# A two-layer decoder on eight cores: who copies the turned maxima of the cross attentions, and where the small work around them stands

## The chip, the cores and the metric

The program runs on the 8 cores of one Trainium2 chip. Each core computes one batch element from start to end and exchanges nothing with the others. The metric is the device time of the slowest core in microseconds. The engines are named TensorE (PE in rows, PEld for its weight loads), VectorE (DVE), ScalarE (ACT), GpSimd (POOL) and SyncE (SP, which issues loads and stores).

## The reference, cut to what matters

Six pre-norm blocks follow each other, each added to the residual `x` of 256 tokens by 128 features:

```python
x = x + L0_attn(ln(x))          # causal attention, differences of softmaxes      "a0"
x = x + L0_xattn(ln(x), ctx)    # cross attention, scores clipped at 10000        "c0"
x = x + L0_ffn(ln(x))           # weights binarized: w + (alpha*sign(w) - w), gelu "f1"
x = x + L1_attn(ln(x))          # attention of hyperbolic points, sqrt, cosh, sinh "a1"
x = x + L1_xattn(ln(x), ctx)    # cross attention and an MLP with relu            "c1"
x = x + L1_ffn(ln(x))           # swiglu on integer weights                       "f2"

def cross(query, key_value):    # both cross attentions: 16 heads of 8, 256 queries, 512 keys
    q = query @ Wq + bq; k = key_value @ Wk + bk; v = key_value @ Wv + bv
    attn = softmax(einsum('bhqd,bhkd->bhqk', q, k) * scale)
    return einsum('bhqk,bhkd->bqhd', attn, v)
```

Only L0_xattn clips its scores, and replaces the whole attention where one of them is not a number. The kernel proves from sums of squares that neither can happen (the "flag"); if the proof fails, a slow path runs.

## The kernel before, in words

Each engine has one queue of instructions in program order; semaphores order the engines against each other.

A cross attention (`c0`, `c1`) takes its 16 heads in 8 units of two. For each unit TensorE computes four score tiles of 128 queries by 512 keys ("fills", L583, into PSUM banks 4 and 5 in turn). VectorE reduces each to a row maximum (L1353). When a unit's four maxima are there, GpSimd splits them into three bf16 parts (`split_pair_max`, L392 to L398), TensorE turns query parts and maxima parts onto the partitions ("max_turn", L699, bank 7), and ScalarE copies the result into the query stack `qc` (L1098, "maxima"). Now the scores less their maximum come out of one product: a "step" is one head (L610, four products of 256 columns), ScalarE takes its exponential (L1107), and TensorE multiplies by the values (L647, "products", a group of four heads into one bank). A group's result is evacuated by ScalarE (L1125), turned (L753, "out_turn") and divided by its sum on VectorE (L1369, L1383, "normalise"). The first step of each unit, the even one, needs the unit's copy in `qc`; the odd one doesn't.

`pe_order`, `dve_order` and `act_order` write each engine's order down by keys: a fill has its number as key, the other items keys computed from it (`step_key`, `turn_key`, `product_steps`), and the sorted list is the queue. `lead` is how many fills a unit's steps stand behind its last fill.

Around this, in `c0` only, stands the flag. TensorE multiplies 54 pieces of the inputs with themselves, and one weight (`grams_pe`, L876): 8 in the tail of `a0`, 47 between the query's projection and its turns. ScalarE copies the sums (L1052), VectorE reduces them to bounds (`flag_dve`, L1560 to L1569), TensorE sums over the partitions (`flag_sums_pe`, L883, behind step 13), VectorE gives the verdict (`verdict_dve`, L1573 to L1577, behind the second normalisation), and every engine loads it and branches.

Two more helpers matter. `binary_weights` makes the binarized weights of `f1` on GpSimd in four pieces of three operations. Warm-up products whose result nobody reads (L469, L682) keep TensorE busy. The hyperbolic attention (`a1`) turns its stacks in four groups (`turns_a1`, L836), with VectorE's copies between two of them (L1513, L1516), and its `exp_map` needs a square root, an exponential and a square root from ScalarE (`hyper_out_act`, L1167), each with its table.

## Time and profile before

| | us |
|---|---|
| median of 3 runs | 221.37 (221.06 to 221.81) |
| the profiled execution | 221.13 |
| its span, core 7 (slowest; others 216.8 to 218.7) | 219.3 |
| TensorE, matmul / weight load busy | 178.6 / 103.5 |
| ScalarE busy | 131.3 |
| VectorE busy | 119.1 |
| GpSimd busy | 80.8 |

The page's busy times are averages over stages with different limits. On core 7 the stages lie as follows: `a0` to about 61 us, `c0` from there to 109, a branch, `f1` from about 118, `a1` from about 128 to 160, `c1` to 208, `f2` to the end. No transfers are in flight during the steps of the two cross attentions (the page's DMA slices are 0 there).

In rows of a timeline the columns are start in us, length in us, engine, line, operation, output and inputs, shapes, count, and in brackets how long the engine had been idle before and what ended that. Equal neighbours are merged into one row with a count. Weight loads (PEld) run beside products (PE).

### The profile page before, as it was taken

Reading aid. Unit: us, or ns where it says so; the run is one execution under the profiler, and the core shown is the slowest. Engines: PE = TensorE matmul, PEld = TensorE weight load, DVE = VectorE, ACT = ScalarE, POOL = GpSimd, SP = SyncE. Lnnn points to the kernel's source line nnn. Section 1 sums busy time; section 2 is a strip of 40 time slices with the busy share of each in tenths; the row PEclk is TensorE's granted clock in tenths of the full one; section 3 lists DMA queues with packets and bytes.
Section 4 is the critical chain, followed back from the end, with each engine's and each line's share of the span. In section 5 each row is a group of like instructions: output and inputs, shape, how many; then the busy total and the mean of one; then the engine's idle time right before and its main releaser. Section 6 shows DMA issues by size and latency. Waiting matters only on the chain.

```text
span 219.3 us, 3997 instructions; the slowest of 8 cores (216.8 to 219.3 us)
## 1 busy us (share of the span) xinstructions
PE 178.6 (81%) x1501; PEld 103.5 (47%) x1501; DVE 119.1 (54%) x325; ACT 131.3 (60%) x206; POOL 80.8 (37%) x191
## 2 busy tenths in 40 slices
PE   7998998989679888598649977795559898987894
PEld 2475666758468433234235754333135444333653
DVE  0457897743553977854114557751666977731132
ACT  7576686557454677166355578883827476664441
POOL 7038887169930488311004001849300221210000
PEclk9999999999988999889966999999758999999579
DMA  6801000149937000000000000029100000000000
GB/s 143 253 23 12 8 1 7 48 95 224 230 82 205 0 3 0 0 3 0 7 7 3 0 0 1 0 75 134 10 0 3 1 0 1 3 0 3 0 0 24
DMA packets 7350, 8.84 MB, mean 40 GB/s; under 512 B 3452, under 2 KB 5116, under 8 KB 7324
## 3 DMA queue, kind: packets, MB, share of 16 engines
q1 hardware_dynamic: 6188, 5.76, 10.9%
q0 software_dynamic: 992, 2.36, 5.2%
q10 hardware_dynamic: 144, 0.39, 0.7%
q8 instruction: 14, 0.23, 0.4%
q14 instruction: 12, 0.10, 0.2%
HBM read 7.48 MB, written 0.98 MB: 39 GB/s over the span
## 4 chain that ended last, share of the span: by engine, by line
PE 61%; ACT 17%; DVE 16%; issue 5%; DVEq 0%
ACT probs L1107 10%; PE ps L647 9%; PE ps L610 7%; PE ps L583 4%; PE ps L931 4%; PE ps L469 3%; PE ps L753 3%; ACT qc L1098 2%; PE ps L793 2%; PE ps L876 2%; PE ps L682 2%; PE ps L799 2%; PE ps L598 2%; PE ps L621 2%; PE ps L527 1%
## 5 line engine op out<-in xcount | busy, mean ns | idle before, releaser
L1107 ACT ACTIVATE probs<-ps 128x1024 f32<-128x1024 f32 (+1 forms) x48 | 45.2, 952 | 28.8 <-PE ps L610 19.8
L1353 DVE TENSOR_REDUCE mx<-ps 128x1 f32<-128x512 f32 x64 | 40.5, 684 | 16.6 <-PE ps L583 16.6
L583 PE MATMUL ps<-ks_c,qc 128*128 128x512 bf16 x64 | 22.9, 394 | 3.7 <-DVE mx L1353 2.8
L610 PE MATMUL ps<-qc,ks_c 128*128 128x256 bf16 x128 | 19.8, 278 | 5.4 <-ACT qc L1098 5.4
L392 POOL CAST nat<-mx 128x4 bf16<-128x4 f32 x16 | 3.2, 201 | 51.9 <-DVE mx L1353 51.7
L647 PE MATMUL ps<-probs,v_c 128*32 128x256 f32 x256 | 19.7, 398 | 1.1 <-ACT probs L1107 1.1
L1369 DVE RECIPROCAL rden<-ps 128x8 f32<-128x8 f32 x20 | 4.1, 207 | 27.1 <-PE ps L753 27.0
L610 PEld LDWEIGHTS ps<-qc,ks_c 128*128 128x128 bf16 x128 | 11.2, 99 | 15.5 <-ACT qc L1098 8.6
L469 PE MATMUL ps<-mask_qk,identb 128*128 128x512 bf16 x55 | 17.8, 485 | 0.0
L1360 DVE TENSOR_REDUCE mx<-ps 128x2 f32<-128x512 f32 x16 | 11.0, 687 | 3.2 <-PE ps L600 2.4
L583 PEld LDWEIGHTS ps<-ks_c,qc 128*128 128x128 bf16 x64 | 5.6, 97 | 14.7 <-DVE mx L1353 12.1
L647 PE MATMUL ps<-probs,v_a 128*32 128x256 f32 (+1 forms) x192 | 11.1, 350 | 1.5 <-ACT probs L1107 1.4
L406 POOL DMA_DIRECT2D ks_c<-parts_k_c x16 | 8.8, 561 | 5.9 <-DMA parts_k_c<-parts_ck 5.9
L753 PE MATMUL ps<-wa,av_sb 128*128 128x128 f32 x40 | 8.2, 287 | 3.3 <-DVE o_all L1383 1.8
L1125 ACT ACTIVATE av_sb<-ps 128x256 f32<-128x256 f32 x20 | 7.6, 382 | 5.2 <-PE ps L647 5.1
L469 PEld LDWEIGHTS ps<-mask_qk,identb 128*128 128x128 bf16 x55 | 6.7, 122 | 8.4 <-issue 5.2
L1015 ACT ACTIVATE qs<-ps 64x512 bf16<-64x512 f32 x14 | 8.0, 588 | 3.6 <-PE ps L527 3.4
L1107 ACT ACTIVATE probs<-ps,eps_col 128x1024 f32<-128x1024 f32 x8 | 8.8, 1114 | 1.5 <-PE ps L617 1.2
L647 PEld LDWEIGHTS ps<-probs,v_c 128*32 128x32 f32 x256 | 5.7, 109 | 8.0 <-issue 4.9
L1416 DVE TENSOR_TENSOR x_res<-ps,x_res 128x256 f32<-128x256 f32 x5 | 2.1, 424 | 13.0 <-PE ps L793 11.1
L931 PE MATMUL ps<-hid 128*128 128x512 bf16 x25 | 7.9, 491 | 1.3 <-DVE hid L1630 1.3
L621 PE MATMUL ps<-qs,ks_a 128*128 128x256 bf16 x32 | 8.8, 275 | 0.1
(282 smaller groups left out, 393.9 us busy)
## 6 DMA issues: line engine op xcount, KB each, us to landing
chk<-ctx_all SPq DMA_DIRECT2D x1, 1344.0 KB, 17.1
ks_c<-parts_k_c POOLq DMA_DIRECT2D x8, 128.0 KB, 4.6
chk<-x_all SPq DMA_DIRECT2D x1, 1024.0 KB, 11.1
parts_k_c<-parts_ck POOLq DMA_DIRECT2D x2, 384.0 KB, 3.5
f2w<-w_f SPq DMA_DIRECT2D x1, 576.0 KB, 5.6
f1w<-w_f SPq DMA_DIRECT2D x1, 512.0 KB, 7.5
ks_c<-parts_k_c POOLq DMA_DIRECT2D x8, 64.0 KB, 6.0
wa<-w_a ACTq DMA_DIRECT2D x1, 384.0 KB, 5.8
```

The source lines that it names most:

```text
L406: eng.dma_start(o[HD * place:HD * (place + count)], v[e, HD * part:HD * (part + count)]).then_inc(done, 16)
L469: nc.tensor.matmul(bank(b), identb[:, :], mask_qk[:, :, :].rearrange("p a b -> p (a b)"), start=True, stop=True)
L583: return nc.tensor.matmul(o, pair_of(h)[base:base + n, qt * P:(qt + 1) * P], k_stack[k][base:base + n, h * SC:(h + 1) * SC], start=True, s ...
L610: last = nc.tensor.matmul(flat[:, kt * S:(kt + 1) * S], kk[:, t * SC + kt * P:t * SC + (kt + 1) * P], pair_of(t), start=True, stop=True)
L621: nc.tensor.matmul(o[:, 0:S], kk[:, kh:kh + P], qh, start=True, stop=False, skip_group_check=True)
L647: last = nc.tensor.matmul(o, vaug[k][:, block_, :], rhs, start=(kt == 0), stop=(kt == c.key_tiles - 1), skip_group_check=True)
L753: last = nc.tensor.transpose(bank(7)[:, qt * P:(qt + 1) * P], av_sb[:, i % 2, qt * P:(qt + 1) * P], ident)
L931: nc.tensor.matmul(bank(0), ones_b[:, 0:P], ones_b, start=True, stop=True)
L1015: nc.scalar.activation(*batch_move(b), ACT.Copy).then_inc(att["a0"]["order_late"], 1)
L1107: nc.scalar.activation(o[:, :, 0:n], slot[:, :, 0:n], ACT.Exp, scale=SCALE, bias=eps_col[:, 2:3] if c.kind == "hyper" else 0.0).then_inc(A ...
L1353: return nc.vector.tensor_reduce(mx[:, f:f + 1], src, AX.X, ALU.max, negate=True)
L1360: return nc.vector.tensor_reduce(ov[:, 1, h:h + 2], src.rearrange("p (h n) -> p h n", h=2), AX.X, ALU.max, negate=True)
```

## The change

- The copy of the turned maxima leaves ScalarE and is made by VectorE (`tensor_copy`), with the same key as before: behind the reduce of the next unit's third fill.
- `lead` of the cross attentions is 3.5 instead of 3. The order of steps among fills stays as it was; the normalisations, and the number of fills with warm-up in `c1`, follow it.
- `flag_dve` moves from behind the 21st reduce to behind the last. The gram products are 25 before the turns and four behind each of the first fills, there in place of the warm-up; ScalarE's copy of their sums moves behind the first exponential.
- The four pieces of `f1`'s weights are made behind all splits of the maxima, not between them.
- The third out_turn of a cross attention stands inside the last group's products; the fourth group of `turns_a1` stands ahead of step 3.
- `c1`'s warm-up writes bank 6. `f2`'s norm has 6 warm-up products, not 8. A square root of a constant is computed at the end of `a1`'s attention, which loads that table.

```diff
-GRAMS = (8, 47)
-NORM_WARM = dict(f1=5, a1=10, c1=8, f2=8)
+GRAMS = (8, 25, 4)
+NORM_WARM = dict(f1=5, a1=10, c1=8, f2=6)
-    c.lead = 6 if kind == "causal" else 3
+    c.lead = 6 if kind == "causal" else 3.5
-            turns.append((first + c.key_tiles + (3.5 if g == c.groups - 2 else 0), g))
+            turns.append((first + c.key_tiles + (1.5 if g == c.groups - 2 else 0), g))
-    at += [(key, ("turns", g)) for g, key in enumerate((-2.0, -1.0, 1.9, 3.9)) if c.kind == "hyper"]
+    at += [(key, ("turns", g)) for g, key in enumerate((-2.0, -1.0, 1.9, 2.0003)) if c.kind == "hyper"]
# dve_order / act_order
+    at += [(turn_key(c, u) + 0.05, ("maxima", u)) for u in range(c.units if c.pool_splits else 0)]
-        at += [(turn_key(c, i) + 0.05, ("maxima", i)) for i in range(c.units)]
# attention_pe
-                        if k in ("c0", "c1") and r == 0 and i < c.unit_fills + c.lead:
+                        if k == "c0" and r == 0:
+                            grams_pe(GRAMS[0] + GRAMS[1] + GRAMS[2] * i, GRAMS[2])
+                        if k == "c1" and i < c.unit_fills + c.lead:
-                                nc.tensor.matmul(bank(7)[:, 0:S], identb[:, :], ...
+                                nc.tensor.matmul(bank(6)[:, 0:S], identb[:, :], ...
# attention_act
-                    if what == "maxima":
-                        act.wait_ge(A["m_tp"], u0 + i + 1)
-                        nc.scalar.activation(qc[:, i * S:(i + 1) * S], bank(7)[:, S:2 * S], ACT.Copy).then_inc(A["m_ev"], 1)
+                        if k == "c0" and r == 0 and i == 1:
+                            act.wait_ge(flag_of["gram"], 1)
+                            nc.scalar.activation(diag..., bank(6)[:, 0:S], ACT.Copy).then_inc(flag_of["gram"], 1)
...
+            nc.scalar.activation(eps_col[:, 3:4], eps_col[:, 0:1], ACT.Sqrt)
             tail_act("a1")
# attention_dve
-                        if k == "c0" and i == 20:
+                        if k == "c0" and i == c.fills - 1:
                             flag_dve()
+                    elif what == "maxima":
+                        dve.wait_ge(A["m_tp"], u0 + i + 1)
+                        nc.vector.tensor_copy(qc[:, i * S:(i + 1) * S], bank(7)[:, S:2 * S]).then_inc(A["m_ev"], 1)
# gpsimd
-                    if k == "c0" and 1 <= u <= 4:
-                        binary_weights(u - 1)
             split_maxima("c0")
+            for i in range(2 * FH1 // PIECE):
+                binary_weights(i)
```

VectorE's queue from the first reduce of `c0`, before (L1353 is a reduce of one fill, L1560 to L1569 the flag arithmetic, L1369 and L1383 a normalisation):

```order
L1353 TENSOR_REDUCE mx<-ps 128x1 x21
L1560 TENSOR_TENSOR sq<-sq,wa0 128x256
L1561 TENSOR_REDUCE both<-sq 128x2
...
L1569 TENSOR_TENSOR both<-both,bounds 128x1
L1353 TENSOR_REDUCE mx<-ps 128x1 x3
L1369 RECIPROCAL rden<-ps 128x8
L1383 TENSOR_TENSOR o_all<-ps,rden 128x2x32
L1353 TENSOR_REDUCE mx<-ps 128x1 x8
```

The same queue now, from its fifth unit to the last copy of `c0` (L1403 is the copy of the turned maxima, L1563 to L1572 the flag arithmetic, L1576 to L1580 the verdict):

```order
L1353 TENSOR_REDUCE mx<-ps 128x1 x4
L1403 CAST qc<-ps 128x256
L1353 TENSOR_REDUCE mx<-ps 128x1
L1563 TENSOR_TENSOR sq<-sq,wa0 128x256
...
L1572 TENSOR_TENSOR both<-both,bounds 128x1
L1369 RECIPROCAL rden<-ps 128x8
L1383 TENSOR_TENSOR o_all<-ps,rden 128x2x32
L1576 COPY bounds<-ps 128x3
...
L1580 TENSOR_TENSOR safe<-bounds 128x1
L1412 TENSOR_LOAD safe
L1403 CAST qc<-ps 128x256
```

A copy stands behind every fourth reduce, and the flag arithmetic, the second normalisation, the verdict and its load now stand between the last reduce and the last copy.

ScalarE's queue at the start of `c0`'s steps, before (L1052 copies the gram sums, L1098 the turned maxima, L1107 is the exponential of a step):

```order
L1052 ACTIVATE sq<-ps 128x256
L1055 ACT_TABLE_LOAD
L1055 ACTIVATE eps_col<-eps_col 128x1
L1098 ACTIVATE qc<-ps 128x256
L1107 ACTIVATE probs<-ps 128x1024 x2
```

The same place now (L1097 copies the gram sums, L1106 is the exponential, L1124 the evacuation of a product):

```order
L1053 ACT_TABLE_LOAD
L1053 ACTIVATE eps_col<-eps_col 128x1
L1106 ACTIVATE probs<-ps 128x1024
L1097 ACTIVATE sq<-ps 128x256
L1106 ACTIVATE probs<-ps 128x1024 x7
L1124 ACTIVATE av_sb<-ps 128x256
```

Exponentials follow each other with no copy of maxima between them.

TensorE's queue in `a1`, before (L836 turns stacks, L617 is a step's scores in two products, L647 products with the values, L753 an out_turn):

```order
L836 MATMUL ps<-identb,nat 128x128 x8
L617 MATMUL ps<-qs 128x512 x2
L647 MATMUL ps<-probs,v_a1 32x256 x8
L617 MATMUL ps<-qs 128x512 x2
L753 MATMUL ps<-wa0,av_sb 128x128 x2
L836 MATMUL ps<-identb,nat 128x128 x8
```

The same place now:

```order
L838 MATMUL ps<-identb,nat 128x128 x8
L617 MATMUL ps<-qs 128x512 x2
L647 MATMUL ps<-probs,v_a1 32x256 x8
L838 MATMUL ps<-identb,nat 128x128 x8
L617 MATMUL ps<-qs 128x512 x2
L755 MATMUL ps<-wa0,av_sb 128x128 x2
```

The last turn has moved from behind the first out_turn to ahead of the fourth step.

## Rows read from the trace of the kernel before

**Rows 1.** The page's chain that ended last, shares of the span by engine.
```profile
PE 61%; ACT 17%; DVE 16%; issue 5%; DVEq 0%
```

**Rows 2.** Timeline of core 7 in the second cross attention, two units.
```profile
180.70 0.39 PE L583 MATMUL ps<-ks_c,qc 128*128 128x512 bf16 x1
...
181.13 1.29 DVE L1353 TENSOR_REDUCE mx<-ps 128x1 f32<-128x512 f32 x2 [0.25 <-PE ps L583]
181.24 0.38 ACT L1098 ACTIVATE qc<-ps 128x256 bf16<-128x256 f32 x1
...
181.68 0.61 PE L610 MATMUL ps<-qc,ks_c 128*128 128x256 bf16 x4 [0.26 <-ACT qc L1098]
...
184.34 0.39 PE L583 MATMUL ps<-ks_c,qc 128*128 128x512 bf16 x1
...
185.50 0.61 PE L610 MATMUL ps<-qc,ks_c 128*128 128x256 bf16 x4 [0.45 <-ACT qc L1098]
```

**Rows 3.** Timeline, first and last even step of the second cross attention (of eight).
```profile
172.22 0.60 PE L610 MATMUL ps<-qc,ks_c 128*128 128x256 bf16 x4 [0.35 <-ACT qc L1098]
...
196.51 0.61 PE L610 MATMUL ps<-qc,ks_c 128*128 128x256 bf16 x4 [0.60 <-ACT qc L1098]
```

**Rows 4.** Timeline, first cross attention: steps 0, 12 and 14.
```profile
74.51 0.60 PE L610 MATMUL ps<-qc,ks_c 128*128 128x256 bf16 x4 [0.35 <-ACT qc L1098]
...
99.36 0.61 PE L610 MATMUL ps<-qc,ks_c 128*128 128x256 bf16 x4 [0.45 <-ACT qc L1098]
...
102.69 0.61 PE L610 MATMUL ps<-qc,ks_c 128*128 128x256 bf16 x4 [0.48 <-ACT qc L1098]
```

**Rows 5.** Timeline of the flag arithmetic, its neighbours on GpSimd and TensorE.
```profile
86.17 0.42 DVE L1560 TENSOR_TENSOR sq<-sq,wa 128x256 f32<-128x256 f32 x1
...
88.32 0.77 DVE L1568 SCALAR_TENSOR_TENSOR bounds<-lam,bounds 128x1 f32<-128x1 f32 x1
88.35 0.72 POOL L1777 TENSOR_TENSOR f1w<-f1w,bin_t 128x256 f32<-128x256 f32 x1
...
89.94 0.39 PE L583 MATMUL ps<-ks_c,qc 128*128 128x512 bf16 x1 [2.75 <-DVE mx L1353]
```

**Rows 6.** Window: from:to, length, TensorE busy, granted clock, DMA; core 0, core 7.
```profile
86.00:96.00 10.00, 6.82 (x64) 1.00 0.01 2
...
86.00:96.00 10.00, 6.99 (x50) 0.83 0.00 0
```

**Rows 7.** Groups by line and form, VectorE: busy us, mean ns, idle before.
```profile
L1383 DVE TENSOR_TENSOR o_all<-ps,rden 128x64 f32<-128x64 f32 x12 | 2.7, 224 | 0.4
...
L1513 DVE CAST qs<-ps 128x512 bf16<-128x512 f32 x3 | 2.1, 686 | 1.5 <-PE ps L836 1.5
...
L1327 DVE COPY bias_q<-ps 128x128 f32<-128x128 f32 x2 | 0.6, 280 | 0.0
```

**Rows 8.** Timeline, the last operation of the verdict.
```profile
102.22 0.16 DVE L1577 TENSOR_TENSOR safe<-bounds 128x1 int32<-128x1 f32 x1
```

**Rows 9.** Timeline, gram products and the turns of the queries.
```profile
64.41 4.09 PE L876 MATMUL ps<-chk 128*128 128x128 bf16 x44
...
66.18 0.43 DVE L1320 TENSOR_TENSOR nat<-f_q,nat 128x256 bf16<-128x256 f32 x1
68.28 0.94 PEld L571 LDWEIGHTS ps<-identb,nat 128*128 128x128 bf16 x16
```

**Rows 10.** Timeline, the last out_turn of the second cross attention.
```profile
202.29 0.41 PE L753 MATMUL ps<-wa,av_sb 128*128 128x128 f32 x2 [0.65 <-DVE o_all L1383]
```

**Rows 11.** Timeline of the hyperbolic attention around step 3.
```profile
140.48 1.40 DVE L1516 CAST qs<-ps 64x512 bf16<-64x512 f32 x2
...
141.61 0.61 PE L617 MATMUL ps<-qs 128*128 128x512 bf16 x2
```

**Rows 12.** Timeline, VectorE behind the first square root of the exponential map.
```profile
155.66 0.17 DVE L1527 TENSOR_SCALAR tok<-tok 128x2 f32<-128x2 f32 x1 [0.83 <-ACT tok L1167]
```

**Rows 13.** Timeline, warm-up products of the last norm.
```profile
208.25 3.15 PE L469 MATMUL ps<-mask_qk,identb 128*128 128x512 bf16 x8
```

More of the change, by code:

```diff
@@ L678, in attention_pe @@
                         score_fill(k, i, P if r == 0 else STACK).then_inc(A["s_mm"], 1)
-                        if k in ("c0", "c1") and r == 0 and i < c.unit_fills + c.lead:
+                        if k == "c0" and r == 0:
+                            grams_pe(GRAMS[0] + GRAMS[1] + GRAMS[2] * i, GRAMS[2])
+                        if k == "c1" and i < c.unit_fills + c.lead:
                             for _ in range(3):
-                                nc.tensor.matmul(bank(7)[:, 0:S], identb[:, :], mask_qk[:, 0:2, :].rearrange("p a b -> p (a b)"),
+                                nc.tensor.matmul(bank(6)[:, 0:S], identb[:, :], mask_qk[:, 0:2, :].rearrange("p a b -> p (a b)"),
                                                  start=True, stop=True)
@@ L943, in _ @@
             project_query("c0")
-            grams_pe(*GRAMS)
+            grams_pe(*GRAMS[:2])
             stacks_pe("c0")
@@ L1049, in split_query_act @@
                     nc.scalar.activation(qc[:, b * 512:(b + 1) * 512], bank(at), ACT.Copy).then_inc(J["ev"], 1)
-                if k == "c0" and r == 0:
-                    act.wait_ge(flag_of["gram"], 1)
-                    nc.scalar.activation(diag[:, :, :].rearrange("p a n -> p (a n)"), bank(6)[:, 0:S], ACT.Copy)\
-                        .then_inc(flag_of["gram"], 1)
                 if r == 0:
@@ L1095, in attention_act @@
                 for what, i in act_order(c):
-                    if what == "maxima":
-                        act.wait_ge(A["m_tp"], u0 + i + 1)
-                        nc.scalar.activation(qc[:, i * S:(i + 1) * S], bank(7)[:, S:2 * S], ACT.Copy).then_inc(A["m_ev"], 1)
-                    elif what == "exp":
+                    if what == "exp":
+                        if k == "c0" and r == 0 and i == 1:
+                            act.wait_ge(flag_of["gram"], 1)
+                            nc.scalar.activation(diag[:, :, :].rearrange("p a n -> p (a n)"), bank(6)[:, 0:S], ACT.Copy)\
+                                .then_inc(flag_of["gram"], 1)
                         act.wait_ge(A["sc"], t0 + i + 1)
```

## The prediction

> **What bounds the kernel now.** I read the chain of waits first [rows 1]: TensorE holds most of it, ScalarE and VectorE about a sixth each, so the kernel is a chain that changes engines, and a part is worth what it does to that chain. Then the timeline of each stage that the change touches, on core 7, the slowest.
>
> In the cross attentions the chain returns every two steps to the same place: the even step's scores (L610) wait for a copy of the turned maxima (L1098) [rows 2]. The fill of the unit's third score tile starts at 180.70, its reduce on VectorE at 181.13, the copy on ScalarE at 181.24, the even step at 181.68: 0.98 us from fill to step. The next such fill starts at 184.34, 2.66 after the step, and its step at 185.50: 1.16, as ScalarE evacuated a product before the copy. The copy itself waits on ScalarE behind the exponential of the odd step. This order repeats in both attentions: eight even steps, the first of the second attention at 172.22 and the last at 196.51, 24.29 us [rows 3].
>
> The first attention takes longer for the same steps: 74.51 to 102.69, 28.18 us [rows 4]. The 3.89 more is the flag arithmetic on VectorE: between two reduces it holds the queue from 86.17 to past 89.09, and TensorE waits 2.75 us at 89.94 [rows 5]. After that wait this core ran at 1.2 GHz for a while: from 86 to 96 us the granted clock is 0.83 here, but 1.00 on core 0 with the same arithmetic [rows 6]. 0.83 over 10 us is 3.4 us at half rate, worth up to 1.7 us; I take 1.6 for the clock and 2.3 for the wait.
>
> **The change, part by part.**
>
> *Copies on VectorE.* The cast of 128x256 from PSUM isn't in the trace. A 128x512 cast takes 0.686, a 128x128 copy 0.280 [rows 7]; halfway in width gives 0.415, which I take, with these two as bounds. What decides is the place in the queue: a copy now stands behind the reduce of the third fill. That reduce starts 0.43 after its fill, two reduces take 1.29 [rows 2], so one holds the queue 0.645; then 0.415 for the copy and 0.06 to the step, as between copy and step now. Fill to step becomes 0.43 + 0.645 + 0.415 + 0.06 = 1.55, less a few hundredths that neighbours in a queue overlap: 1.50 instead of 0.98 or 1.16. With 2.66 from step to fill a unit takes 4.16, against 3.82 (181.68 to 185.50). ScalarE's relief doesn't help: its exponentials wait for the step.
>
> Over the seven intervals between even steps: two before products begin are set by VectorE alone, four reduces (2.58, in a queue some 0.1 less), a copy (0.36 so) and a wait near 0.34: 3.18 each. Three with products: 4.16 each. One also has a normalisation before its reduces, which the half fill moves one reduce later (two operations of 0.22 [rows 7], 0.34 of them not hidden): 4.50. The last has no reduces behind it: 3.20. Sum 6.36 + 12.48 + 4.50 + 3.20 = 26.54 against 24.29, +2.25; the first step comes 0.25 later, its copy waiting for a seventh reduce. **+2.5** for the second attention. By the copy's bounds it is 2.5 - 8 x 0.135 = 1.4 or 2.5 + 8 x 0.27 = 4.7; if the copy could run straight after its turn, fill to step is about 1.03 and the term 0 or a little below.
>
> The first attention up to its thirteenth step has the same terms but the last interval (3.20 against 99.36 to 102.69, 3.33 [rows 4]), so **+2.6**.
>
> *Flag arithmetic.* Taken out of the middle: **-3.9**. It now stands behind the last reduce, ahead of the second normalisation, the verdict and the last copy, and step 14 waits for that copy. From the start of step 12: last reduce done +0.56; arithmetic 3.1 as measured, 2.0 without what it waited for GpSimd, I take 2.6; normalisation 0.45 [rows 7]; the verdict's five operations of 0.16 with 0.03 between [rows 8] 0.95, and 0.4 for waits; the register load of the verdict, before idle time and now ahead of the copy, 0 to 1.4 (between the verdict's end at 102.38 and where TensorE, which loads the same word, goes on), I take 0.2; copy and step 0.5. Together 5.7 against 3.33: **+2.4**, bounds +1.6 and +4.5. TensorE meanwhile does two small things in some 3.5 us, a longer rest than the one that cost the clock, so the rest of the attention is likely to run at half rate: **+1.6**, bounds 0 and 2.5.
>
> A rule bears on this term. The trace shows the clock falling on core 7 and not on core 0 for the same wait [rows 6]. The Trainium skill (TensorE: Matmul & The Clock Gate, "What's actually happening") says that the monitor behind the clock runs freely, not started by the kernel, so that the moment of a change differs from run to run. By that rule the term is a chance for each core; without it the sum is 1.6 lower.
>
> *Weights' pieces.* Twelve GpSimd operations of 0.72 [rows 5], 0.80 apart, 9.6 us, move behind the last maxima. The feed-forward behind the attention wants them some 18 us after that: covered by the attention's tail and the branch, nothing. Between the maxima they delayed no step: the first steps of both attentions are alike. But they now run beside the flag arithmetic, which also waited there before (0.77 for an operation of 0.16, ending with GpSimd's of 0.72 [rows 5, 8]); hence the waits above.
>
> *Gram products.* 44 of one source take 4.09 us [rows 9], 0.093 each; 22 fewer stand before the turns of the queries, 2.05. Those turns start at 68.28, but their last input is ready at 66.61 (66.18 + 0.43), so **-1.6**. Bound the other way: if the shorter run leaves the clock low for longer, that costs as much as the fall above, 1.6, and nothing is left. In the fills the products replace warm-up products of like length; the copy of the result now stands between two exponentials, where ScalarE has room (its maxima copies are gone): nothing. The second attention's eighth warm-up group lies in the wait for the first copy: nothing.
>
> *Output turn.* The third turn moves between the last products, so its normalisation is done when the fourth wants its bank. There TensorE waits 0.65 for it [rows 10]; the turn itself takes some 0.3 ahead: -0.3 in each attention, **-0.6**.
>
> *Hyperbolic attention.* The last turn of queries and keys moves ahead of step 3. It waits for VectorE's copies, done at 141.88 (140.48 + 1.40), where step 3 now starts at 141.61 [rows 11]. So it runs from 141.92 for 0.4 and step 3 starts at 142.32, 0.7 later. ScalarE goes from one exponential to the next there with gaps of one or two tenths, so nearly all stays: **+0.65**, bounds 0 and 0.9. Behind it the root's table is loaded early. VectorE waited 0.83 for the root [rows 12]; the root itself with two handovers takes some 0.3 of it, the rest was the load: **-0.5**. The early load lies in ScalarE's wait for the last turn, which it just fills.
>
> *Last norm.* Two of eight warm-up products fewer; the eight take 3.15 [rows 13], so at most 0.8; as the normalised rows come shortly before the eight end, I take **-0.2**.
>
> Sum: -1.6 + 2.6 - 3.9 + 2.4 + 1.6 + 2.5 - 0.6 + 0.65 - 0.5 - 0.2 = +2.95. The profiled execution took 221.13 (219.3 of span and 1.8 around it), 0.24 under the median of 221.37; 221.13 + 2.95 = 224.1, and I say **224.0**.
>
> **The rivals.**
>
> *The copies ride along.* VectorE idles between reduces, so the copies could fit without moving the even step, and ScalarE's freed time shows. Then +2.5 and +2.6 go: 219.0, faster. For it: VectorE waits for fills in every unit. Against: the reduce stands directly ahead in the queue and starts 0.43 after its fill, later than ScalarE's copy could wish [rows 2]. It decides if fill to step stays under 1.1.
>
> *A cheap end of the first attention.* No operation waits for GpSimd and the clock stays: 1.6 for the clock and some 0.6 of waits go: 221.8, no change. For it: core 0 kept its clock [rows 6]. Against: the wait is longer than before.
>
> *GpSimd holds every two-input operation.* Seven such operations of VectorE lie beside its twelve pieces; 0.6 each instead of the 1.0 I put down in all, and the load at its bound: +3.2 + 1.2, less what overlaps, near 227.5. For it: 0.77 against 0.16 [rows 5, 8]. Against: other small operations nearby passed unhindered.
>
> *The clock stays low at the start.* The grams' gain is lost: 225.6.
>
> **How the numbers follow.** Forecast 45% (its own range 222.3 to 226.0), copies ride along 14%, cheap end 18%, GpSimd holds all 10%, low clock at the start 13%. A measurement tells 0.3%, 0.66 us. Faster: the first rival and a third of the second, 0.20; within 0.3%: 0.11, from the second; slower 0.69. The range runs from 219.5 to 226.6: most of the first rival lies below, most of the third above.
>
> **What would show it.** In the profile after, the wait of the even steps names VectorE's copy instead of ScalarE's, 1.5 us from third fill to step, 26.5 us for eight even steps in the second attention. In the first, no wait of 2.75 in the middle, but step 14 some 5.7 us behind step 12, and half rate behind it. The turns of the queries start 1.6 us sooner after the projection. Step 3 of the hyperbolic attention stands behind the turn. The prediction is wrong if the second attention isn't longer than 25 us between those steps, or if step 14 follows step 12 within 4 us.

## The result and the profile after

The changed kernel takes 226.96 us (median of 4, 226.38 to 227.21) against 221.22 us for the kernel before in the same comparison (220.73 to 221.81): a ratio of 1.0244, with a 95% interval from 1.0216 to 1.0273. It is slower, as forecast, but by 5.7 us instead of 2.6, and 0.36 us beyond the upper end of the range. In some executions, whatever the kernel, the cores of one die run at a lower granted clock and the whole takes some per cent longer (three edits and three small moves, below, once took 224.69 us with 0.86 on two cores); the ratios given here leave such executions out, medians and ranges keep them.

The profiled execution took 226.38 us; its cores span 221.8 to 224.6 us, core 7 the longest as before. The chain of waits of the page, shares of the span by engine, answers to [rows 1]:

```profile
PE 53%; DVE 30%; ACT 8%; issue 5%; DMA 2%; DVEq 0%
```

VectorE has risen from 16% to 30% of the chain, ScalarE has fallen from 17% to 8%, TensorE from 61% to 53%. The timeline of core 7 in one unit of the second attention answers to [rows 2]; its first row is one even step, its last the next:

```profile
182.27 0.61 PE L610 MATMUL ps<-qc,ks_c 128*128 128x256 bf16 x4 [0.54 <-DVE qc L1403]
...
184.93 0.39 PE L583 MATMUL ps<-ks_c,qc 128*128 128x512 bf16 x1
...
185.35 0.69 DVE L1353 TENSOR_REDUCE mx<-ps 128x1 f32<-128x512 f32 x1 [0.26 <-PE ps L583]
185.96 0.41 DVE L1403 CAST qc<-ps 128x256 bf16<-128x256 f32 x1
...
186.43 0.61 PE L610 MATMUL ps<-qc,ks_c 128*128 128x256 bf16 x4 [0.79 <-DVE qc L1403]
```

From step to third fill 2.66 us, as before; from fill to step 1.50, of which the reduce and the copy behind it are 1.02. The copy takes 0.41. Steps 0 and 14 of that attention now stand at 176.01 and 202.41, 26.40 us apart (24.29 before, [rows 3]).

The end of the first attention, VectorE's queue of core 7 with GpSimd and TensorE beside it, from step 12 to step 14 (3.33 us in [rows 4]):

```profile
98.28 0.61 PE L610 MATMUL ps<-qc,ks_c 128*128 128x256 bf16 x4 [0.79 <-DVE qc L1403]
...
98.74 0.42 DVE L1563 TENSOR_TENSOR sq<-sq,wa 128x256 f32<-128x256 f32 x1
...
100.15 0.72 POOL L1775 TENSOR_TENSOR bin_t<-bin_t,alpha 128x256 f32<-128x256 f32 x1
100.22 0.67 DVE L1571 SCALAR_TENSOR_TENSOR bounds<-cols,bounds 128x1 f32<-128x1 f32 x1
...
100.93 0.77 DVE L1571 SCALAR_TENSOR_TENSOR bounds<-lam,bounds 128x1 f32<-128x1 f32 x1
100.95 0.72 POOL L1779 TENSOR_TENSOR bin_t<-bin_t,f1w 128x256 f32<-128x256 f32 x1
101.72 0.16 DVE L1572 TENSOR_TENSOR both<-both,bounds 128x1 f32<-128x1 f32 x1
...
102.04 0.23 DVE L1383 TENSOR_TENSOR o_all<-ps,rden 128x64 f32<-128x64 f32 x1
...
102.82 0.29 PE L701 MATMUL ps<-identb,nat 128*128 128x128 bf16 x2
...
103.12 0.20 DVE L1580 TENSOR_TENSOR safe<-bounds 128x1 int32<-128x1 f32 x1
...
104.28 0.42 DVE L1403 CAST qc<-ps 128x256 bf16<-128x256 f32 x1 [0.96 <-DVE safe L1580]
...
104.76 1.02 PE L610 MATMUL ps<-qc,ks_c 128*128 128x256 bf16 x4 [1.66 <-DVE qc L1403]
```

6.48 us: 0.46 to the arithmetic, 3.14 for it, 0.39 for the normalisation, 1.05 for the verdict, 0.96 in which VectorE does nothing but load the verdict's word, 0.48 for copy and step. The four score products of step 14 take 1.02 where those of step 12 took 0.61: the clock has fallen. The window from there to the last normalisation (from and to, length, busy time and count of PE, PEld, DVE, ACT and POOL, granted clock, DMA share, GB/s) has a granted clock of 0.78:

```profile
104.70:112.50 7.80, 6.68 (x60) 2.49 (x60) 0.64 (x4) 2.71 (x4) 4.56 (x7) 0.78 0.01 3
```

The whole by stages, each the mean over the eight cores of the differences between the starts of the rows named (the end is that of the issue of the output's store), beside the forecast's own terms for the stage:

| stage, us | before | after | difference | forecast |
|---|---|---|---|---|
| start to the query projection | 63.63 | 64.00 | +0.37 | 0 |
| projection to step 0 | 11.10 | 10.09 | -1.01 | -1.35 |
| step 0 to step 12 | 24.29 | 23.15 | -1.14 | -1.55 |
| step 12 to step 14 | 3.33 | 6.48 | +3.15 | +2.4 |
| step 14 to the last normalisation | 6.47 | 8.17 | +1.70 | +1.3 |
| to step 0 of the second attention | 63.18 | 63.23 | +0.05 | +0.4 |
| steps 0 to 15 there | 25.39 | 27.51 | +2.12 | +2.25 |
| step 15 to the end | 18.64 | 18.88 | +0.24 | -0.5 |
| sum | | | +5.48 | +2.95 |

### The profile page after: what moved, and what is told of

Read it like the earlier page. It is cut to its first block, busy times and chain, and to the rows that moved or that the text cites. A ratio compares the mean times of both kernels' runs of the same rounds, so it can differ in the third digit from the quotient of the medians.

```text
span 224.6 us, 3958 instructions; the slowest of 8 cores (221.8 to 224.6 us)
## 1 busy us (share of the span) xinstructions
PE 176.7 (79%) x1481; PEld 101.5 (45%) x1481; DVE 123.9 (55%) x341; ACT 126.5 (56%) x191; POOL 80.8 (36%) x191
## 4 chain that ended last, share of the span: by engine, by line
PE 53%; DVE 30%; ACT 8%; issue 5%; DMA 2%; DVEq 0%
DVE mx L1353 11%; PE ps L647 11%; PE ps L610 6%; PE ps L583 3%; PE ps L933 3%; ACT probs L1106 3%; DVE qc L1403 3%; PE ps L795 2%; PE ps L809 2%; DMA qs<-m_rows 2%; PE ps L598 2%; PE ps L617 2%; PE ps L755 2%; PE ps L621 1%; PE ps L527 1%
## 5 line engine op out<-in xcount | busy, mean ns | idle before, releaser
L1106 ACT ACTIVATE probs<-ps 128x1024 f32<-128x1024 f32 (+1 forms) x48 | 45.3, 953 | 43.5 <-PE ps L610 34.0
L1353 DVE TENSOR_REDUCE mx<-ps 128x1 f32<-128x512 f32 x64 | 41.4, 683 | 15.3 <-PE ps L583 15.3
L583 PE MATMUL ps<-ks_c,qc 128*128 128x512 bf16 x64 | 22.4, 385 | 1.4
L647 PE MATMUL ps<-probs,v_c 128*32 128x256 f32 x256 | 21.4, 420 | 0.6 <-ACT probs L1106 0.5
L1369 DVE RECIPROCAL rden<-ps 128x8 f32<-128x8 f32 x20 | 4.1, 206 | 28.4 <-PE ps L755 28.3
L469 PE MATMUL ps<-mask_qk,identb 128*128 128x512 bf16 x53 | 14.4, 424 | 0.0
L647 PE MATMUL ps<-probs,v_a 128*32 128x256 f32 (+1 forms) x192 | 11.2, 351 | 2.3 <-ACT probs L1106 2.3
L1124 ACT ACTIVATE av_sb<-ps 128x256 f32<-128x256 f32 x20 | 7.6, 382 | 7.2 <-PE ps L647 7.2
L1106 ACT ACTIVATE probs<-ps,eps_col 128x1024 f32<-128x1024 f32 x8 | 8.6, 1112 | 2.4 <-PE ps L617 2.2
L647 PEld LDWEIGHTS ps<-probs,v_c 128*32 128x32 f32 x256 | 5.7, 113 | 8.4 <-issue 5.9
L469 PEld LDWEIGHTS ps<-mask_qk,identb 128*128 128x128 bf16 x53 | 5.7, 107 | 6.2 <-issue 1.9
L647 PEld LDWEIGHTS ps<-probs,v_a 128*32 128x32 f32 x192 | 5.0, 110 | 7.5 <-ACT probs L1106 4.6
```

What stands on the lines that cost most here:

```text
L469: nc.tensor.matmul(bank(b), identb[:, :], mask_qk[:, :, :].rearrange("p a b -> p (a b)"), start=True, stop=True)
L583: return nc.tensor.matmul(o, pair_of(h)[base:base + n, qt * P:(qt + 1) * P], k_stack[k][base:base + n, h * SC:(h + 1) * SC], start=True, s ...
L647: last = nc.tensor.matmul(o, vaug[k][:, block_, :], rhs, start=(kt == 0), stop=(kt == c.key_tiles - 1), skip_group_check=True)
L1106: nc.scalar.activation(o[:, :, 0:n], slot[:, :, 0:n], ACT.Exp, scale=SCALE, bias=eps_col[:, 2:3] if c.kind == "hyper" else 0.0).then_inc(A ...
L1124: nc.scalar.activation(av_sb[:, i % 2, :], av_bank(c, i), ACT.Copy)\
L1353: return nc.vector.tensor_reduce(mx[:, f:f + 1], src, AX.X, ALU.max, negate=True)
```

## The experiments

Where the clock holds, the steps and the end of an attention that is not edited take the same time on every core and in every kernel within some hundredths (25.39 in the last column), so these stages are compared, and whole times where they can tell. Means over the eight cores, in us:

| kernel | steps 0 to 12 | 12 to 14 | 14 to last normalisation | second attention, 0 to 15 |
|---|---|---|---|---|
| before | 24.29 | 3.33 | 6.47 | 25.39 |
| after | 23.15 | 6.48 | 8.17 | 27.51 |
| copies only | 27.65 | 4.47 | 6.99 | 27.51 |
| copies back | 21.22 | 5.42 | 7.35 | 25.39 |
| flag late only | 21.02 | 4.32 | 6.48 | 25.39 |
| pieces back | 23.16 | 5.45 | 6.81 | 27.51 |
| verdict behind | 23.16 | 5.42 | 7.29 | 27.51 |
| copy first | 21.18 | 7.37 | 8.07 | 25.54 |
| Gram products only | 24.60 | 3.33 | 6.48 | 25.39 |
| three edits | 21.22 | 3.33 | 6.48 | 25.39 |
| three edits less the Gram products | 21.01 | 3.33 | 6.48 | 25.39 |
| three edits and three small moves | 21.22 | 3.33 | 6.50 | 25.39 |

### Copies alone

```diff
 # the kernel before, with (cut; the number of fills with warm-up stays as it was)
-    c.lead = 6 if kind == "causal" else 3
+    c.lead = 6 if kind == "causal" else 3.5
-                    if what == "maxima":                      # ScalarE
+                    elif what == "maxima":                    # VectorE
```

> The kernel before with one part of the change: the eight copies of the turned maxima of each cross attention on VectorE, behind the third fill's reduce, steps half a fill later; flag arithmetic, Gram products and all else as before. Theory 1 (the copy stands in VectorE's queue behind a reduce): from third fill to even step 1.5 us instead of 1.0 to 1.2; the second attention's first to last step takes 27.5 instead of 25.4 us, the first attention's steps 0 to 12 grow by 2.1 as well, as the flag arithmetic's stall stays; total near 225.4. Rival (the copies fit into VectorE's idle time, and the loss lies in other parts): both attentions as before, total 221.2.

Measured: 228.59 us against 221.33, a ratio of 1.026 (1.018 to 1.033). The second attention took 27.51 on every core: theory 1. The first lost more than expected: its stall stayed (6.71 us for the interval between even steps that holds it on core 1, against 6.14 before), and the interval behind took 5.6 to 7.0 where 4.41 stands in the second attention, part of it at the lower clock, on all eight cores; and step 12 to 14 grew by 1.14 although no arithmetic stands there. The timeline of core 1 shows why:

```profile
105.16 0.16 DVE L1577 TENSOR_TENSOR safe<-bounds 128x1 int32<-128x1 f32 x1
106.28 0.42 DVE L1400 CAST qc<-ps 128x256 bf16<-128x256 f32 x1 [0.96 <-DVE safe L1577]
```

The verdict and its load stand ahead of the last copy as soon as the copy is VectorE's. The copies alone cost more than the whole change.

### Copies back on ScalarE

```diff
 # the changed kernel, with (cut)
-                    elif what == "maxima":                    # VectorE
+                    if what == "maxima":                      # ScalarE
```

> The changed kernel with only the copies of the turned maxima back on ScalarE; the steps stay half a fill later, the flag arithmetic stays behind the last reduce. Theory 1: the second attention goes back to 25.4 us between its first and last step and the first attention's steps 0 to 12 to 21.0 us; if the later steps were the cause and not the copies, they stay at 27.5 and 23.15. Step 12 to step 14 of the first attention: 5.2 us if the last turn of the maxima itself waits for the normalisation that stands behind the flag arithmetic, 3.3 us if only the copy's place did it; 6.5 if neither. Total by theory 1 with 5.2: 221.5; with 3.3: 219.6.

Measured: 221.41 us against 221.33, a ratio of 1.000 (0.997 to 1.004); theory 1 said 221.5. Both attentions went back to ScalarE's pace, so the copies are the cause and not the later steps. Step 12 to 14 took 5.31 or 5.32 on six cores, and 5.55 and 5.87 on two whose clock had fallen between these steps (granted 0.89 and 0.83). Core 0:

```profile
98.55 0.39 PE L885 MATMUL ps<-both,ones 128*128 128x3 f32 x2 [1.73 <-DVE both L1572]
98.64 0.23 DVE L1386 TENSOR_TENSOR o_all<-ps,rden 128x64 f32<-128x64 f32 x1
...
98.86 0.64 PE L647 MATMUL ps<-probs,v_c 128*32 128x256 f32 x8
...
99.43 0.29 PE L701 MATMUL ps<-identb,nat 128*128 128x128 bf16 x2
...
99.75 0.38 ACT L1096 ACTIVATE qc<-ps 128x256 bf16<-128x256 f32 x1 [1.88 <-PE ps L701]
...
100.19 0.61 PE L610 MATMUL ps<-qc,ks_c 128*128 128x256 bf16 x4 [0.48 <-ACT qc L1096]
```

The time is the one expected, but the wait that ends last is another than theory 1 had it. TensorE's queue holds the flag's sum over the partitions (L885) behind step 13, ahead of products and of the last turn of the maxima, and there it waits 1.73 us for the last operation of the arithmetic. The normalisation, for which the last turn waits too as it writes the bank that the normalisation reads, is done at 98.87; the turn starts 0.56 later, behind the products. So whoever copies, step 14 stands behind the arithmetic, by TensorE's own queue. No run moved the flag's sum; by these rows that would bring at most 0.56 us in this kernel (an estimate).

### The flag arithmetic alone

```diff
 # the kernel before, with
-                        if k == "c0" and i == 20:
+                        if k == "c0" and i == c.fills - 1:
                             flag_dve()
```

> The kernel before with only the flag arithmetic moved behind the last reduce of the first cross attention; copies on ScalarE. Theory 1 (it moves a stall and does not remove it): steps 0 to 12 go from 23.3 (cores that keep the clock) or 24.9 us (the others) to 21.0 on every core; step 12 to 14 grows from 3.3 to 5.2, and the rest of the attention runs at a lower clock, 6.5 to about 8 us from step 14 to the last normalisation; total near 221. Rival (the end of the attention hides it): step 12 to 14 stays 3.3, total 218.

Measured: 219.45 us against 221.33, a ratio of 0.981 (0.972 to 0.991); both theories were half right. Steps 0 to 12 took 21.02 on every core, 3.3 less on the mean and 3.8 less than core 7 had taken. Step 12 to 14 took 4.32, between the two (TensorE waits 0.73 us ahead of the flag's sum), and no core lost its clock behind it. Core 0, the timeline of the arithmetic and then the window from step 14 on (granted clock 1.00, where it was 0.78 on core 7 of the changed kernel):

```profile
95.88 0.41 DVE L1560 TENSOR_TENSOR sq<-sq,wa 128x256 f32<-128x256 f32 x1
...
97.36 0.22 DVE L1568 SCALAR_TENSOR_TENSOR bounds<-cols,bounds 128x1 f32<-128x1 f32 x1
97.62 0.22 DVE L1568 SCALAR_TENSOR_TENSOR bounds<-lam,bounds 128x1 f32<-128x1 f32 x1
97.87 0.16 DVE L1569 TENSOR_TENSOR both<-both,bounds 128x1 f32<-128x1 f32 x1
```

```profile
99.70:106.20 6.50, 5.00 (x60) 2.27 (x60) 0.64 (x3) 2.71 (x4) 0.00 (x0) 1.00 0.01 4
```

Without GpSimd's pieces beside it the arithmetic takes 2.15 us (95.88 to 98.03), and the two operations that took 0.67 and 0.77 in the changed kernel take 0.22 each.

### The pieces of the weights back, and the verdict behind the copy

```diff
 # first kernel: the changed kernel, with
+                    if k == "c0" and 1 <= u <= 4:
+                        binary_weights(u - 1)
-            for i in range(2 * FH1 // PIECE):
-                binary_weights(i)
 # second kernel: the changed kernel, with verdict_dve() and VectorE's load of the verdict
-                        if k == "c0" and i == 1:               # behind the second normalisation
+                        if k == "c0" and i == c.units - 1:     # behind the last copy
```

> The changed kernel with only the weights' pieces of GpSimd back between the maxima. Theory 1 (an operation of VectorE with two tensor inputs waits for a GpSimd piece that runs beside it): the flag arithmetic takes 2.15 instead of 3.14 us and step 12 to step 14 of the first attention falls from 6.48 to 5.5; the steps before are not delayed by the pieces, 23.15 stays. Rival (the arithmetic is that long in itself, or the pieces delay the steps): 6.5 stays, or steps 0 to 12 take over 23.4.

> The changed kernel with the verdict's five operations and VectorE's load of it behind the last copy of maxima instead of ahead of it. Theory 1 (verdict, load and copy stand in one queue ahead of step 14): step 12 to 14 falls from 6.48 to about 5.3, as the last turn still waits for the normalisation behind the flag arithmetic. Rival (the load costs nothing ahead of the copy, only the arithmetic counts): at least 6.0.

Measured in one execution each, 225.18 and 224.70 us. With the pieces back step 12 to 14 took 5.45 on all cores, 1.03 less, and steps 0 to 12 stayed at 23.16: 0.99 in the arithmetic, which took 2.15 us on every core, and 0.04 in the verdict's last operation (0.16 instead of 0.20). With the verdict behind it took 5.35 on seven cores, 1.13 less, and 5.88 on one whose clock had fallen between the steps (granted 0.84). The times are those of theory 1 both times; the last turn waits in TensorE's queue behind the flag's sum, as with the copies back. First kernel, core 0, the second of the two operations that GpSimd had held:

```profile
98.70 0.22 DVE L1571 SCALAR_TENSOR_TENSOR bounds<-lam,bounds 128x1 f32<-128x1 f32 x1
```

The second kernel's core 0:

```profile
103.08 0.28 PE L701 MATMUL ps<-identb,nat 128*128 128x128 bf16 x2
103.40 0.42 DVE L1403 CAST qc<-ps 128x256 bf16<-128x256 f32 x1 [0.89 <-PE ps L701]
...
103.88 0.61 PE L610 MATMUL ps<-qc,ks_c 128*128 128x256 bf16 x4 [0.52 <-DVE qc L1403]
```

So the 3.15 us are settled: 0.99 for the arithmetic ahead of the flag's sum and the turn (flag late only, 4.32 - 3.33), 1.00 for GpSimd's pieces beside it (copies back on cores with their clock, 5.32 - 4.32), 1.16 for verdict and load ahead of the copy (after, 6.48 - 5.32). These three differences add up by the way they are taken; the kernels with one part taken back bear them out, with 1.03 for the pieces and 1.13 for verdict and load, and so do the copies alone, with 1.14 for verdict and load.

### The copy ahead of the reduce

```diff
 # the changed kernel, with
-    at += [(turn_key(c, u) + 0.05, ("maxima", u)) ...
+    at += [(turn_key(c, u) - 0.3, ("maxima", u)) ...
```

> The changed kernel with VectorE's copy of the turned maxima ahead of the third fill's reduce instead of behind it. Theory 1 (the cost is the reduce ahead in the queue): a unit with products takes about 3.9 instead of 4.16 us, the second attention's first to last step 25.7 to 26.3 instead of 27.5. Rival (VectorE as a whole is what bounds, four reduces and a copy to a unit): 27.5 stays, or grows, as the reduces come later. ScalarE's copies took 25.4.

Measured in one execution: 224.61 us; the second attention takes 25.54, less than theory 1 had expected. Core 0, one unit:

```profile
182.39 0.39 PE L583 MATMUL ps<-ks_c,qc 128*128 128x512 bf16 x1
...
182.93 0.42 DVE L1403 CAST qc<-ps 128x256 bf16<-128x256 f32 x1 [0.36 <-PE ps L701]
183.27 1.28 DVE L1353 TENSOR_REDUCE mx<-ps 128x1 f32<-128x512 f32 x2
...
183.41 0.61 PE L610 MATMUL ps<-qc,ks_c 128*128 128x256 bf16 x4 [0.30 <-DVE qc L1403]
...
187.09 0.61 PE L610 MATMUL ps<-qc,ks_c 128*128 128x256 bf16 x4 [0.30 <-DVE qc L1403]
```

Fill to step is 1.02, a unit 3.68: less than ScalarE's 3.82. But the first two intervals between even steps, before products begin, are longer than with ScalarE's copies (3.09 and 3.17 against 2.90 and 2.92), and the whole from step 0 to 15 is 0.15 longer. So of the 2.12 us lost, 1.97 were the place in the queue; 0.15 stay with the copy on VectorE even there. At the end of the first attention the earlier step 12 only meets the same arithmetic: 7.08 to 7.86 to step 14.

### Gram products alone

```diff
 # the kernel before, with
-GRAMS = (8, 47)
+GRAMS = (8, 25, 4)
```

with the products behind the fills and the copy behind the first exponential, as in the change.

> The kernel before with only the Gram products split (25 ahead of the turns of the queries, four behind each fill) and the copy of their result moved behind the first exponential. Theory 1 (the gain depends on the clock): on cores where the products ran at 1.2 GHz the time from the query projection to its turns falls from 5.2 to 3.6 us, on cores at 2.4 GHz only from 3.67 to 3.58, mean 1.0 less; part comes back in the fills, total near 220.5. Rival 1: the 1.6 us reaches the end of every core, 219.6. Rival 2: nothing reaches the end, 221.2.

Measured: 222.29 us (219.72 to 223.43) against 221.33, which tells nothing. The stage tells: projection to turns 3.58 or 3.59 on seven cores and 4.13 on one (4.93 on the mean before, 3.67 on core 2), projection to step 0 10.02 instead of 11.10. The windows of the kernel before over its products, core 2 and then core 7, show why the gain differs by core:

```profile
64.40:68.40 4.00, 4.00 (x63) 3.87 (x62) 2.01 (x6) 1.42 (x4) 0.00 (x0) 1.00 0.83 283
...
64.40:68.40 4.00, 4.00 (x48) 4.00 (x47) 2.01 (x6) 1.20 (x3) 0.00 (x0) 0.62 0.71 167
```

At a granted clock of 1.00 the 44 products were nearly hidden, at 0.62 they held the turns up. Of the 1.08 us, 0.31 came back in steps 0 to 12 (24.60 instead of 24.29; 23.53 instead of 23.31 on cores that keep the clock). Why the rest did not show in the whole time is not settled; in the profiled execution the projection itself, ahead of all that the edit touches, came 0.8 us later on the mean (62.8 to 65.3 among the cores of the kernel before).

### Three edits, and what the others add

```diff
 # "three edits" (cut): the kernel before, with the split Gram products, the early root's table, and
-                        if k == "c0" and i == 20:
-                            flag_dve()
+                        if k == "c0":
+                            if i == 0:
+                                flag_ops = flag_dve()          # now yields behind each operation
+                            for _ in range({19: 2, 23: 3, 27: 3}.get(i, 0)):
+                                next(flag_ops)
```

> The kernel before with three edits: the flag arithmetic spread over three of VectorE's waits in the first cross attention (two operations behind the 20th reduce, three behind the 24th, three behind the 28th), the root's table loaded ahead, the Gram products split as in the change; copies of maxima stay on ScalarE. Theory 1: steps 0 to 12 of the first attention 21.0 to 21.4 us, step 12 to 14 3.33, the hyperbolic stage 0.56 shorter, the start of the first attention 1.1 shorter behind the projection; total 216.5 to 217.5. Rival (the operations don't fit into the waits of 0.8 to 1.1 us, as the table's 0.42 us operations and GpSimd's pieces stand in them): steps 0 to 12 near 22.5, total 218.5.

Measured: 217.01 us against 222.19, a ratio of 0.977 (0.970 to 0.985), faster than both kernels. Steps 0 to 12 take 21.22, step 12 to 14 3.33, and all cores keep their clock to the last normalisation. The operations lie in VectorE's waits; core 0 shows the dearest and the last group's first:

```profile
83.48 0.90 DVE L1564 TENSOR_TENSOR sq<-sq,wa 128x256 f32<-128x256 f32 x1
...
91.15 0.21 DVE L1575 SCALAR_TENSOR_TENSOR bounds<-cols,bounds 128x1 f32<-128x1 f32 x1
```

The first took 0.90 instead of 0.42 beside a piece of GpSimd's. Two more kernels show what single parts add to this one: without the split Gram products,

> The kernel before with two edits: the flag arithmetic spread over VectorE's waits and the root's table loaded ahead; the Gram products as before. Beside the kernel with the three edits (217.0 us) it tells what the Gram products bring. Theory 1: from the query projection to the first step 11.1 us on the mean of the cores instead of 10.0, the rest alike, total near 218. Rival (their gain is lost in the spread of the cores): total 217.0.

and with the change's three small moves:

> The kernel with the three edits and with the change's three small moves added: the last turn of queries and keys ahead of step 3 in the hyperbolic attention, the third output turn between the last products of the cross attentions, six warm-up products instead of eight ahead of the last norm. Theory 1: the hyperbolic attention's steps end 0.74 us later, the two others are worth nothing (last exponential to last normalisation 3.70 us, last step to end 18.03 on cores that keep the clock); total 217.0 + 0.7 = 217.7. Rival (the moves pay as the prediction had it, 0.6 and 0.2 for the last two): total 217.0.

Without the Gram edit: 220.16 us (218.48, 219.00, 221.32 and 221.74) against 221.74. Projection to step 0 is 11.02 instead of 9.91 as expected. But steps 0 to 12 take 21.01 instead of 21.22: with the edit the copy of the Gram sums (0.38 us) stands between the first two exponentials, and step 2 follows step 0 after 3.18 instead of 2.90 us. So the edit is worth some 0.9 us in these two stages, not 1.1. In the profiled execution the projection came 0.97 later and the tail was 0.80 longer, in parts that the edit does not touch, so the total says little of it. With the small moves: 217.55 us against 221.74, a ratio of 0.979 (0.975 to 0.983). From the last exponential to the last normalisation 3.71 instead of 3.70, and 18.06 instead of 18.03 from the last step to the end on cores that keep the clock: two of the moves are worth nothing. The stage with the hyperbolic attention is 1.25 longer, of which the trace of after shows 0.74 as the turn's (below); the rest is not settled.

## Why the prediction was right and wrong

The direction was right, and so was the mechanism of the copies. What failed is the sum: the load of the verdict was put at 0.2 us and takes 0.96, the arithmetic beside GpSimd at 2.6 and takes 3.14, the output turns were to bring 0.6 and bring nothing, and terms that hang on the clock were read from core 7 alone.

**Copies: right, a little too dear.** 1.50 us from fill to step came as worked out, the cast at 0.41 near the chosen 0.415. The second attention lost 2.12 and its first step 0.18 (4.99 us from first fill to step 0 before, 5.17 after, core 7), against 2.5. In the first attention steps 0 to 12 lost 1.93 (23.15 against 21.22 with the copies back), where 2.35 was forecast. The sentence on a copy straight behind its turn (1.03) was confirmed at 1.02 by the kernel with the copy first. "The copies ride along" fell: fill to step was 1.50, its deciding point 1.1.

**Flag arithmetic out of the middle: right for core 7 alone.** 24.85 to 21.02 is -3.8 there, but three of the eight cores had not lost their clock in the middle, and gained 2.3; the mean is -3.3, where -3.9 was forecast. The rule of the Trainium skill that the prediction cites (TensorE: Matmul & The Clock Gate, "What's actually happening"), by which the moment of a change differs from run to run, fits that: in one execution the same queue cost the clock on five cores and not on three. The prediction names this chance and then makes the sum on one core as if it stood for all.

**Flag arithmetic at the end: the step that failed most, by its size.** The order of the queue, half rate behind it and step 14's wait for the copy were as put; +2.4 measured 3.15. The load of the verdict, taken at 0.2 out of 0 to 1.4, is 0.96 ahead of a copy. The arithmetic, taken at 2.6, is 3.14; of the 0.4 put down for other waits 0.1 was needed. I chose the low end for the load because nothing in the trace of before waited behind it. But the load itself is in that trace, on VectorE's queue ahead of idle time (core 7; shortest, median and longest in ns, first and last start in us):

```profile
L1409 DVEq TENSOR_LOAD <-safe x1: 552/552/552, 102.4 to 102.4; - x1
L1409 DVEq FUSED_REGOPS  x1: 222/222/222, 103.0 to 103.0; - x1
L1409 DVEq SEQ_ASSERT  x1: 35/35/35, 103.3 to 103.3; - x1
```

That is 0.81 us for the load and the two register operations behind it, 0.96 with the gaps around them: the price could be read beforehand. With it the forecast would have been 224.8, with the arithmetic at the 3.1 of the kernel before as well 225.3. The half rate was right on the mean: +1.70 with the output turn at nothing, against +1.6, but 0.96 to 2.18 among the cores.

**GpSimd's pieces: costed at nothing in themselves, at 1.0 as waits within the sum; the experiments gave 1.00 to 1.03.** That the sizes agree is luck: 0.6 was put into the arithmetic and 0.4 into what follows it, and 0.99 and 0.04 were measured. The rival "GpSimd holds every two-input operation" was nearer in time (227.5) but held in part: of the arithmetic only two operations met a piece, the rest had passed before the pieces began at 100.15. The trace agrees with the Trainium skill (SBUF - State Buffer, "Who interferes with whom"), by which a VectorE instruction with two inputs in SBUF contends with a GpSimd instruction that reads SBUF: 0.22 became 0.67 and 0.77, while two of the verdict's operations with one tensor input, at 102.75 and 102.94 beside a later piece, kept their 0.15.

**Output turn: wrong, -0.6 was 0.** Core 7, second attention, to be read beside [rows 10]:

```profile
206.25 0.44 PE L755 MATMUL ps<-wa,av_sb 128*128 128x128 f32 x2
206.62 1.07 PE L647 MATMUL ps<-probs,v_c 128*32 128x256 f32 x16
...
208.19 0.44 PE L755 MATMUL ps<-wa,av_sb 128*128 128x128 f32 x2 [0.51 <-ACT av_sb L1124]
```

The turn at 206.25 holds the last products up by 0.37, their evacuation follows them, and the fourth turn waits 0.51 for that instead of 0.65 for the normalisation. Before, the turn ran beside the evacuation. I had counted the wait that goes and not the evacuation that becomes late.

**Last norm: right for core 7, next to nothing on the mean.** Before, core 7 ran the eight products at a granted clock of 0.60 ([rows 13], 3.15 us), and its next product started 0.34 us behind VectorE's normalised rows. On the other seven cores the warm-up took 1.7 to 2.3 us and the next product started 0.06 behind the rows. In the profiled executions of all kernels here a wait of 0.34 to 0.39 stands on 4 of 48 cores with eight products and on none of 48 with six, so the -0.2 is some -0.3 on a few cores and 0 on the rest.

**Hyperbolic attention and root: right.** Core 7, to be read beside [rows 11, 12]:

```profile
145.36 0.62 PE L838 MATMUL ps<-identb,nat 128*128 128x128 bf16 x8 [0.26 <-DVE qs L1519]
...
145.81 0.59 PE L617 MATMUL ps<-qs 128*128 128x512 bf16 x2
...
159.47 0.17 DVE L1530 TENSOR_SCALAR tok<-tok 128x2 f32<-128x2 f32 x1 [0.27 <-ACT tok L1166]
```

Counted from the last normalisation of the first attention, step 3 moved from 32.45 to 33.27 and the end of the attention by 0.74 (0.65 forecast); the root's wait fell from 0.83 to 0.27, -0.56 (-0.5 forecast; -0.47 on the mean of the cores).

**Gram products: right for core 7, small on the mean.** There projection to step 0 fell by 1.43 (11.34 to 9.91), first copy included; 1.35 was forecast. But core 7's projection came at 65.22 instead of 63.17, in a stage that the change leaves alone, and the mean gain of the cores was 1.01. The copy of the sums between two exponentials, put at nothing, cost nothing here: step 2 follows step 0 after 3.12 us, as with the copies alone; with ScalarE's copies it cost 0.2. "The clock stays low at the start" came on some cores, by 0.43 us at most (9.91 to 10.34 from projection to step 0).

Together, by the table of stages, 5.48 less 2.95 is 2.53 too little: 0.75 for the end of the first attention, 0.8 for the output turns and the last norm, 0.34 + 0.41 for terms read mostly from core 7 alone (of the 0.41, the flag arithmetic is 0.63 and the copies -0.22), 0.37 at the projection, and -0.14 in what is left. The range ended at 226.6, as the load at its own bound was put into one rival of 10% and not into the forecast's range. What stays open is the 0.37 at the projection and which cores lose their clock when. The stage ahead of the projection is the same in all kernels here, and its mean lies between 63.25 and 64.88 us among their executions, so the 0.37 need not come from the change.

## What to carry to other kernels

Work that is given to an idle engine costs by its place in that engine's queue: behind a 0.69 us reduce the same copy lost 2.12 us in an attention, ahead of it 0.15. Arithmetic that is in the way is cured only in part by moving it behind the last step of its loop, since what is queued behind it there (a sum on TensorE, verdict, register load, copy) lies on the chain: alone it took 3.3 us from the middle and put 1.0 at the end; spread over the engine's waits it cost nothing that shows (21.01 us for steps 0 to 12, 21.02 with the arithmetic late). What an engine does ahead of idle time, a register load as here, has a length in the trace, and that is most of its price once something stands behind it (0.81 of 0.96 us here). And a term that a clock decides is read from all cores, not from the slowest one of one execution.

## What the runs showed of the hardware that was not expected

- A load of one word into a VectorE register, behind the operation that writes the word, holds the queue for 0.96 us: the same in after, with copies alone, with the pieces back and with the copy first. Of it 0.55 is the load and 0.26 are two register operations behind it.
- How long TensorE's work was stretched between steps 12 and 14 did not by itself settle the clock behind it. The first exponentials behind step 14 were late by the clock on 0 of 8 cores with 3.33 or 4.32 us between steps 12 and 14, on 2 with 5.45, on 5 in both kernels with 5.42 on the mean, on 8 with 6.48 or more; but also on 4 with 4.47 (copies alone), those whose steps 0 to 12 had been the longest, 28.2 to 28.3.
- GpSimd's pieces of 0.72 us hold an operation of VectorE for most of their own length: 0.67 and 0.77 instead of 0.22, 0.90 instead of 0.42.
